# The order of the table pieces in the last passes of a scoring matmul

**Profiler page.** One profiled execution on the slowest core, in us unless ns is written; L12 is line 12 of the kernel. 1 busy time (PEld: TensorE's weight loads), 2 busy tenths in 40 slices (PEclk: granted clock), 3 DMA queues, 4 the chain that ended last, 5 costly groups with the idle time before them and its releaser, 6 DMA issues.

```text
span 2479.9 us, 48702 instructions
## 1 busy us (share of the span) xinstructions
PE 2271.6 (92%) x18533; PEld 1255.0 (51%) x18533; DVE 1413.5 (57%) x4105; ACT 1184.8 (48%) x2210; POOL 1531.4 (62%) x1609
## 2 busy tenths in 40 slices
PE   3555579999999999999999999999999999999996
PEld 2444455555555555555555555555555554333332
DVE  4676676666667666667666666666666665000000
ACT  1111124444554455555555555555555555666663
POOL 7777777777777777777777777777777740000000
PEclk9677689999999999999999999999999999999999
DMA  5222249999999999999999899988999988999999
GB/s 176 53 54 53 53 149 346 369 374 357 328 319 382 356 328 330 327 362 345 331 330 321 305 327 324 331 304 303 327 329 321 327 319 314 353 347 399 413 417 384
DMA packets 230424, 755.60 MB, mean 305 GB/s; under 512 B 45744, under 2 KB 46000, under 8 KB 230192
## 3 DMA queue, kind: packets, MB, share of 16 engines
q1 hardware_dynamic: 178992, 647.52, 69.8%
q0 software_dynamic: 51200, 104.96, 13.7%
HBM read 342.70 MB, written 409.60 MB: 303 GB/s over the span
## 4 chain that ended last, share of the span: by engine, by line
PE 62%; POOL 25%; issue 8%; DMA 3%; DVE 1%; ACT 0%; SPq 0%; ACTq 0%; DVEq 0%
PE sc_ps L371 44%; POOL emb L356 25%; PE l_ps L413 4%; PE a_ps L397 4%; PE et_ps L387 4%; DMA scores<-stage 2%; PE a_ps L455 1%; PE a_ps L467 1%; PE b_ps L471 1%; PE a_ps L401 1%; PE b_ps L461 1%; PE a_ps L452 1%; DMA emb<-table,idx 0%; ACT stage L505 0%; PE l_ps L426 0%
## 5 line engine op out<-in xcount | busy, mean ns | idle before, releaser
L356 POOL DMA_INDIRECT emb<-table,idx x1600 | 1530.5, 957 | 488.6 <-issue 487.0
L371 PE MATMUL sc_ps<-tab,final_t 128*128 128x512 f32 x3136 | 1513.4, 606 | 14.0 <-ACT stage L505 13.9
L505 ACT ACTIVATE stage<-sc_ps 128x512 f32<-128x512 f32 x1568 | 930.6, 595 | 747.8 <-PE sc_ps L371 716.4
L371 PEld LDWEIGHTS sc_ps<-tab,final_t 128*128 128x128 f32 x3136 | 517.9, 189 | 626.6 <-ACT stage L505 350.4
L521 ACT ACTIVATE emb_t<-et_ps 128x512 f32<-128x512 f32 (+1 forms) x448 | 243.0, 548 | 404.1 <-PE et_ps L387 403.7
L387 PE MATMUL et_ps<-const,emb 128*128 128x128 f32 x1600 | 256.7, 281 | 84.1 <-DMA emb<-table,idx 75.5
L387 PEld LDWEIGHTS et_ps<-const,emb 128*128 128x128 f32 x1600 | 192.9, 143 | 254.8 <-issue 165.1
L610 DVE TENSOR_REDUCE plain<-emb_t 128x16 f32<-128x512 f32 x384 | 263.4, 686 | 57.5 <-ACT emb_t L521 44.1
L397 PE MATMUL a_ps<-emb,cpad 128*32 128x129 f32 x6144 | 212.4, 291 | 3.4 <-DVE cpad L570 3.4
L413 PE MATMUL l_ps<-emb_t,q_pads 128*8 128x192 f32 x4096 | 195.2, 347 | 0.0
L397 PEld LDWEIGHTS a_ps<-emb,cpad 128*32 128x32 f32 x6144 | 182.2, 117 | 17.8 <-issue 10.2
(11 more groups left out here) (78 smaller groups left out, 1403.3 us busy)
## 6 DMA issues: line engine op xcount, KB each, us to landing
scores<-stage SPq DMA_DIRECT2D x776, 512.0 KB
tab<-table_t SPq DMA_DIRECT2D x448, 512.0 KB
emb<-table,idx POOLq DMA_INDIRECT x1600, 4.3
scores<-stage SPq DMA_DIRECT2D x8, 336.0 KB
tab<-table_t SPq DMA_DIRECT2D x4, 336.0 KB
idx<-index SPq DMA_DIRECT2D x1, 787.5 KB, 4.3
w_sb<-w SPq DMA_DIRECT2D x1, 256.0 KB, 4.8
wt_sb<-w_t SPq DMA_DIRECT2D x1, 256.0 KB, 5.0
```

Source lines behind the costliest of these rows:

```text
L356: pool.indirect_dma_start(emb[b][:, t, 0:HID], None, table, bass.IndirectOffsetOnAxis(ap=idx[:, f, t:t + 1], axis=0),).then_inc(gathered[b ...
L371: nc.tensor.matmul(sc_ps[n % 2][:, 0:cols(q, c)], final_t[:, m * P:(m + 1) * P], tab[u % RING][:, c * COLS:c * COLS + cols(q, c)], start=T ...
L505: nc.scalar.activation(stage[store % STAGES][:, c * COLS:c * COLS + cols(q, c)], sc_ps[n % 2][:, 0:cols(q, c)], ACT.Copy).then_inc(copied, 1)
```

**Timings so far.**

- median of 3 runs: 2481.62 us (2480.34 to 2483.47)
- the profiled execution's own time: 2481.66 us
- its span in the profile: 2479.9 us
- TensorE (PE) busy: 2271.6 us, 92%
- ScalarE (ACT) busy: 1184.8 us, 48%
- VectorE (DVE) busy: 1413.5 us, 57%
- GpSimd (POOL) busy: 1531.4 us, 62%
- DMA: 755.60 MB, mean 305 GB/s
- chain that ended last, by line: product matmul L371 44%, gather of embeddings L356 25%, each other line 4% or less

**Reference program.**

```python
item_emb = lut[seq]                                   # (1024, 200, 128)
u = (item_emb @ s_w + s_b).reshape(b, s, K, HIDDEN).transpose(0, 2, 1, 3)
for _ in range(3):
    capsule_b = jnp.where(m == 0, -10000.0, capsule_b)
    c = jax.nn.softmax(capsule_b, axis=1)
    v = squash(jnp.einsum('bks,bksd->bkd', c, u))
    capsule_b = capsule_b + jnp.einsum('bksd,bkd->bks', u, v)
w = jax.nn.softmax(jnp.einsum('bd,bkd->bk', last_item, v), axis=-1)
final = jnp.einsum('bk,bkd->bd', w, v)
score = final @ emb_table.T                           # (1024, 100000)
```

**Patch.** The list of (pass, piece) is built in the same order as before up to the first pass that needs tile 7. From there, the pieces of all seven passes are put into one list: piece k of a pass of length `len(run)` gets the position (k + 0.5) / `len(run)`, and the list is sorted by it. The number of tiles per piece, two products each, then goes 2, 1, 4, 2, 1, 2, 1, 4, 2, 1, 2, 1, 1, 2, 1, 4, ... to the end. Products, loads and stores are as many as before. The wait of TensorE for a finished tile is issued only where a higher tile is needed than for the piece before.

```diff
 def load_table():
 
-    return [(n, q) for n, (_, first, end) in enumerate(PASSES) for q in range(first, end)]
+
+    pieces = [[(n, q) for q in range(first, end)] for n, (_, first, end) in enumerate(PASSES)]
+    late = next(n for n, (tiles, _, _) in enumerate(PASSES) if max(tiles) == BATCH // P - 1)
+    rest = [((k + 0.5) / len(run), piece) for run in pieces[late:] for k, piece in enumerate(run)]
+    return sum(pieces[:late], []) + [piece for _, piece in sorted(rest)]
...
                 if n == START_OF_LOAD[u]:
                     pe.wait_ge(tab_in[u % RING], 16 * (u // RING + 1))
-                    if u == 0 or LOADS_OF_TABLE[u][0] != LOADS_OF_TABLE[u - 1][0]:
-                        pe.wait_ge(final_done, (max(PASSES[LOADS_OF_TABLE[u][0]][0]) + 1) * P // GROUP)
+                    last = max(PASSES[LOADS_OF_TABLE[u][0]][0])
+                    if u == 0 or last > max(PASSES[LOADS_OF_TABLE[u - 1][0]][0]):
+                        pe.wait_ge(final_done, (last + 1) * P // GROUP)
```

**After the run.** The kernel now needs 0.58% less time.

| | before | after |
|---|---|---|
| median | 2482.73 us (2480.34 to 2483.47, 6 runs) | 2468.18 us (2466.01 to 2469.65, 6 runs) |
| the profiled execution's own time | 2481.66 us | 2466.01 us |
| its span | 2479.9 us | 2464.2 us |

The ratio is 0.9942, 95% interval 0.9933 to 0.9952: the change makes the kernel 14.6 us, 0.6%, faster. The spans of the two profiled executions differ by 15.7 us.

A forecast was written before the change was run, and what follows sets the result against it. After the last body TensorE sets the pace until one-tile pieces ask more than the DMA gives. From 2481.6 us, 12 us of stops and 3 us of drain were taken off, giving 2467 us, range 2462 to 2475.

The forecast's parts named there:

- What limits each run: After the last body: four-tile pieces ask the DMA for about 350 GB/s, two-tile about 417, one-tile about 555; only the last isn't met.
- The DMA keeps its rate in the mix: After the last body: evenly dealt pieces ask for 425 GB/s against 417 given; 146.25 MB take 351 us.
- the slower ending: From 2100 us on: mixed loads and stores get only 380 GB/s, ending near 2487 us; a slower kernel had 3%.
- 12 us of the stops go: After the last body: of TensorE's 13.5 us of stops behind ScalarE, about 12 us vanish.
- 6 us of backlog: DMA queue after the last body: 8 GB/s short for about 305 us leaves 2.4 MB, some 6 us, waiting.
- 15 us that eight stage buffers allow: After the last body: eight stage buffers at 1.89 us each absorb 15 us of backlog, so TensorE hardly pauses.
- the 417 of the sum: After the last body: the DMA rate in GB/s assumed for the mix, against 425 GB/s asked for.
- 2 to 4 us of the drain go: End of the kernel: with a nearly empty queue ahead of the last store, 2 to 4 of about 8 us vanish.
- The waits taken out cost nothing: TensorE's waits for finished tiles: already met before the change, so removing them gains nothing.

**Why the prediction was right, and where its terms were off.**

The main cause of the 14.6 us gained: after the last body, TensorE needs 0.94 us a product, and the bytes that go with a product depend on how many tiles share a piece of the table. A piece for four tiles asks for about 350 GB/s, for two about 417, for one about 555, and the DMA gives 417 to 419 when it is fullest. In three unbroken runs, four-tile, two-tile, one-tile, the first left DMA time unused and the last starved: ScalarE waited 30.2 us for stage buffers, TensorE stopped 13.5 us behind it, and 7.7 us passed from ScalarE's last copy to the end, while the last store drained. Dealt out evenly, the same 146 MB move at 406 to 417 GB/s from the start, TensorE stops 3.1 us and the drain is 3.1 us. With the old order and only half of the table data loaded for the one-tile pieces, the kernel took 2465.9 us with stops of 1.2 us, against 2483.8 before: bytes are the cause. With the one-tile pieces dealt out among the two-tile ones alone, it took 2483.3 us, no gain; among the four-tile ones alone, 2468.1 us, the whole gain: it is the DMA time left unused beside the four-tile pieces that pays.

Point by point:

- **What limits each run.** The prediction took from the bytes that the four- and two-tile runs fit under the DMA's rate and the one-tile run doesn't. Right: the half-loaded kernel, asking for 416 GB/s in the place of 555 in its one-tile run, lost nearly all of its stops.
- **The DMA keeps its rate in the mix.** Right: it gave 417 GB/s from 2200 to 2390 us, and the slower ending, by 380 GB/s and 2487 us, didn't come. The Trainium skill, page "DMA: Bandwidth & Descriptors", section "Specifications", puts the fabric ceiling at the SBUF side at 435 GB/s; the trace stays under it, with 417 at 96%. The same table has about 358 GB/s as the HBM limit per core; here the one core that the kernel runs on moved 417 GB/s between HBM and SBUF, so that line doesn't bind in this case.
- **12 us of the stops go.** They shrank from 13.5 to 3.1 us, by 10.4. The step that was too hopeful: 6 us of backlog in the DMA queue, held against 15 us that eight stage buffers allow (8 x 1.89 us), so that TensorE should hardly pause. Both numbers were off. The time from a store's issue to its last landing, read from the two traces as the mean of stretches of 20 us, shows it:

| stores issued from | before, us | after, us |
|---|---|---|
| 2100 to 2120 | 4.9 | 5.4 |
| 2200 to 2220 | 3.7 | 8.0 |
| 2300 to 2320 | 6.1 | 11.4 |
| 2360 to 2380 | 6.8 | 13.7 |
| 2400 to 2420 | 15.4 | 13.2 |
| 2440 to 2460 | 15.2 | 4.5 |

In the kernel after, a store takes 5.4 us at the start, before a backlog has built up, and a buffer is also out of use for the 1.4 us in which two copies fill it. By an estimate from these, a store may take 8 x 1.89 - 1.4 = 13.7 us before ScalarE has to wait, which leaves 8.3 us for backlog and not 15. And the backlog grew by 13.7 - 5.4 = 8.3 us and not by 6, so the allowance was used up: ScalarE's first wait for a buffer ends at 2351.5 us, 250 us after the last body, and its last at 2417.7, just before the loads run out. Why it grew by 8 us is open; in the first 80 us the DMA carried 402 GB/s, less than the 417 of the sum. In the other orders the same mistake shows: an allowance of 12 us was taken there. With the three runs in the opposite order, 14 to 17 us of stops were reckoned and 18.1 measured; with two- and one-tile pieces mixed, 11 and 16.9. With 8.3 us in place of 12 the same sums give about 19 and 15.

Two of the stores, in the chain of waits of the kernel after (start, length in us, what):

```profile
2378.31 14.23 DMA scores<-stage
...
2403.59 14.12 DMA scores<-stage
2417.72 0.02 issue
2417.74 0.61 ACT stage L510
```

- **2 to 4 us of the drain go.** It shrank by 4.6 us, from 7.7 to 3.1. The mechanism held: in the last 25 us only stores are left, the DMA falls to 276 GB/s, and the last store finds a nearly empty queue. Only the size was off. It made up for what the stops fell short: 12 + 3 = 15 us foretold, 10.4 + 4.6 = 15.0 us measured. That these two misses of 1.6 us cancel is luck.
- **The waits taken out cost nothing.** Right: with them alone taken out, the order as before, the ratio was 0.9997 (0.9988 to 1.0007).
- **The time.** 2467 us foretold, 2468.2 measured.

**What to carry to other kernels.**

Where one engine works through pieces of unequal reuse while loads and stores run beside it, write down the bytes per unit of its time for each kind of piece and hold them against the DMA rate that the trace shows at its fullest. If the average fits and one kind doesn't, deal the pieces out so that those with spare DMA time stand beside those that lack it; mixing two kinds that are both at or over the rate gained nothing here (2483.3 against 2483.8 us). Stage buffers carry over a short surplus, but their allowance is less than buffers times period: take off the time in which a buffer is filled and the time that a store takes anyway (here 15.1 - 1.4 - 5.4 = 8.3 us). Leave a stretch of low demand for the end, as it shortens the drain of the last store.

**What the runs showed of the hardware.**

- The DMA's full rate hardly depends on the mix of loads and stores: 419 GB/s with as many loads as stores (2160 to 2200 us of the order one, two, four tiles), 417 with one load to about two stores (2200 to 2300 us of the kernel after). The longest execution with the one-tile pieces dealt out among the four-tile ones alone carried only 409 and 402 GB/s for 100 us while TensorE waited; why is open.
- With only stores left in a nearly empty queue, a store of 512 KB landed 2.6 us after its issue (the last ones of the kernel after), and the span ended 3.1 us after the last copy. In the starved stretch of the kernel before, stores took 15 us on the mean; its last store, of 336 KB, still took 7.1 us, and the span ended 7.7 us after the last copy.
- The share of time in which the DMA engines are busy says little of what is spare: 0.97 at 350 GB/s, 1.02 to 1.03 at 406 to 419.
- An order that starves TensorE early costs as much as one that starves it late (2486.1 and 2483.8 us), though TensorE then runs at full pace for the last 175 us: lost time on the limiting engine isn't made good by slack behind it.
